# A decoder layer on one core: attention's start, its stacked operands and the expert prologue in another order

## The chip, the core and the metric

The kernel runs on one core of a Trainium2 chip. A core has five engines that run side by side, each with an in-order queue of its own: TensorE (PE: matmuls, also used with an identity to turn tiles), VectorE (DVE), ScalarE (ACT), GpSimd (POOL) and SyncE (SP, which here only issues DMAs). They meet through semaphores: an instruction waits until a counter has a value, and the ones queued behind it on the same engine wait too. The metric is the device time in microseconds.

## The reference, cut to what matters

Input x is 8 batches x 256 tokens x 512. Three sublayers follow one another, each with a residual and a layernorm:

```python
x = layernorm(x + attn(x, w_qkv, w_proj))          # 16 heads of 32, causal
x = layernorm(x + xattn(ctx, ctx, x, ssm_kernel, D, 8))   # causal convolution of k*v, gated with q
x = layernorm(x + ffn(x, router_w, wg, wu, wd, sg, su, sd))
# attn: both products with quantised operands
#   w -> clip(round(w / mean|w|), -1, 1) * mean|w|      x -> round(x * 127 / max|x of the token|)
# ffn: gates = softmax(x @ router_w.T), top 2 of 8 experts (width 352), normalised;
#   silu(x @ wg[e]) * (x @ wu[e]) @ wd[e] for the two, plus a shared expert of twice that width on every token
```

## The kernel before, in words

**Attention, 0 to 362 us.** VectorE sums the absolute weights (`wsum`, L474) as four 1 MB chunks land, three of `w_qkv` and one of `w_proj`; TensorE adds the sums over partitions; VectorE rounds the four chunks to ternary (L486 to L488); TensorE turns them (L655), ScalarE copies them to `wT`. Each batch of x is rounded to integers (`quantize`, L502 ff.), turned and multiplied by the weights (`qkv`, L681, L688). `scale_qk` (L522) gives the scaled q and k as `real`, ScalarE writes their upper part `hi`, POOL the remainder in place of `real`. The scores need a product of three terms (high x high, high x low, low x high), which one matmul of 96 rows makes if the parts lie stacked: `qst` and `kst` hold, per head, three groups of 32 partitions. Parts that already lie on the right partitions are copied there by ScalarE (`copy_piece`), the rest is moved by 20 DMAs per batch: `stack` on SP (six `qst<-hi`, six `kst<-hi`, two `qst<-real`) and `stack_low` on POOL (two and four of `real`). Row group j is the 32 partitions from which a head's q and k come; a head's place in the stacks is its group and its column, and the heads run in an order that crosses the groups.

Softmax needs the row maxima first: `scores_for_max` (L705 ff.) makes the scores of all 16 heads, `row_max` (L531) reduces them on VectorE, TensorE turns the result (`turn_max`, L717), and SP puts it as a row under `qst` (`max_row`), so that the second scores come out with the maximum subtracted. Batches overlap: while batch b's scores and values are made, the queues hold the maximum scores of b+1 and the products of b+2. Before each batch's maximum scores TensorE waits for all its stacks:

```python
if h == 0:
    pe.wait_ge(s_stack[e], stacked(b, e, STACK))
    pe.wait_ge(s_low[e], stacked(b, e, LOW))
    pe.wait_ge(stack_copy, 4 * (b + 1))
```

**Convolution, 362 to 537 us**, untouched: Toeplitz matmuls (L1079).

**Experts, 537 to 1146 us.** The prologue turns the convolution's output back (`turn_conv`, L1774), adds it to x (L1553), takes the layernorm (statistics L1556, scales L1562 to L1572, ScalarE's normalise L1447) in groups of `LG2` = 4 token tiles, turns each chunk of 256 tokens (`turn_tokens`, L1785), splits it into high (`high_rows`, L1441) and low parts (`low_rows`, L1647), and makes the router's logits (`logits`, L1817; turned back by `turn_logits`, L1826). Every float32 product is made as three: high x high, low x high, high x low.

Then come jobs of 256 rows: `gate_and_up` (L1862, three parts f of 24 matmuls), `hidden` rows on ScalarE and VectorE (L1468, L1656, L1472, L1658), `down` (L1881, 18 matmuls), which TensorE makes one job late. The first eight jobs run the two shared units over the chunks of `FIRST` = [6, 7, 0, 1]; then 23 routed jobs, whose rows are scattered by expert to a buffer in HBM and read back (`xrow`, turned at L1793); then the shared units over chunks 2 to 5. The routed jobs need the list of slots: `choose` (top two experts, on VectorE, L1579 to L1604) behind job 0, TensorE's `prefix` and VectorE's `place` (L1610 to L1635) behind job 1, POOL's 32 scatters (L1399) and SP's loads of `xrow` (L1326). The order of every queue is written out by hand: `passes(job, after={0: choose, 1: place})` on VectorE.

## Time and profile before

| | |
|---|---|
| median of 3 runs | 1152.47 us (1149.67 to 1153.33) |
| profiled execution | 1147.78 us |
| its span, first to last instruction | 1146.0 us |
| TensorE busy | 1011.9 us, 88% of the span |
| VectorE, ScalarE, GpSimd busy | 756.9, 485.8, 309.8 us |
| mean granted TensorE clock | 0.945 |

In slices of 28.65 us, in tenths (9 is 90% or more):

```profile
PE   1679888988884999997659999999999999999995
...
DVE  6546776777555699998853523666666666665666
...
PEclk9869998899886999998859999999999999999998
```

A digit of PE under 9 is a slice in which TensorE waited; PEclk is the clock that it was granted. A row of a timeline reads: start, duration, engine, line of the kernel, operation, tiles out<-in, count, and in brackets the idle time before it and what ended it.

### The profile page before, as it was taken

The page shows a single profiled execution, that of the slowest core. Times are in us where ns is not written, and L with a number is a line of the kernel's source. Part 1 is how long each engine was busy: PE and PEld are TensorE (multiplying, and loading weights), DVE is VectorE, ACT ScalarE, POOL GpSimd, SP SyncE. Part 2 cuts the span into 40 slices and gives each one's busy share as a digit, 9 for nine tenths or more (in the row PEclk, how much of TensorE's full clock was granted, in tenths as well). Part 3 has the DMA queues.
Part 4 walks back from the last instruction along what each step waited for, and adds up shares of the span by engine and source line. Part 5 has one row for each costly group of instructions (what it writes and reads, how often), then busy time and mean ns, then how long its engine had stood idle before and what let it go on. Part 6 is the DMA issues. An engine that isn't in the chain of part 4 may idle for free.

```text
span 1146.0 us, 19809 instructions
## 1 busy us (share of the span) xinstructions
PE 1011.9 (88%) x7048; PEld 878.6 (77%) x7064; DVE 756.9 (66%) x1494; ACT 485.8 (42%) x776; POOL 309.8 (27%) x465
## 2 busy tenths in 40 slices
PE   1679888988884999997659999999999999999995
PEld 1467666766663877776538999999999999999994
DVE  6546776777555699998853523666666666665666
ACT  1536565655551200000443212565655655653322
POOL 1432122321230577775430460000000000004332
PEclk9869998899886999998859999999999999999998
DMA  8341235333501244444200453577777777664433
GB/s 295 90 96 40 59 93 130 83 84 96 129 2 45 69 133 134 134 134 143 76 0 1 171 201 105 173 242 248 237 237 235 233 241 226 225 210 130 137 112 110
DMA packets 82363, 158.60 MB, mean 138 GB/s; under 512 B 7576, under 2 KB 35352, under 8 KB 82304
## 3 DMA queue, kind: packets, MB, share of 16 engines
q1 hardware_dynamic: 74880, 134.73, 37.8%
q0 software_dynamic: 7424, 23.08, 6.6%
q8 instruction: 38, 0.62, 0.2%
q14 instruction: 21, 0.17, 0.0%
HBM read 99.89 MB, written 36.78 MB: 119 GB/s over the span
## 4 chain that ended last, share of the span: by engine, by line
PE 47%; DVE 4%; issue 1%; ACT 1%; POOLq 0%; ACTq 0%
PE psum L1862 28%; PE psum L1881 13%; PE psum L1793 2%; PE psum L1817 1%; PE psum L1785 1%; DVE stats L1556 1%; DVE xs L1553 1%; PE psum L1826 0%; PE psum L1774 0%; DVE got L1685 0%; DVE xs L1690 0%; DVE n L1569 0%; DVE ve L1562 0%; DVE xl L1647 0%; ACT xs L1462 0%
## 5 line engine op out<-in xcount | busy, mean ns | idle before, releaser
L1079 PE MATMUL psum<-kv,toep 128*128 128x288 f32 x640 | 155.4, 406 | 0.8 <-ACT cT L977 0.8
L1079 PEld LDWEIGHTS psum<-kv,toep 128*128 128x128 f32 x640 | 121.5, 190 | 34.5 <-ACT cT L977 1.0
L1408 POOL DMA_INDIRECT got<-yg,slot_i x32 | 32.3, 1008 | 404.1 <-DMA yg<-yout 361.1
L1862 PE MATMUL psum<-xh,wh_g 128*128 128x256 f32 (+1 forms) x468 | 134.2, 287 | 0.0
L1862 PE MATMUL psum<-xl,wh_u 128*128 128x256 f32 (+1 forms) x468 | 131.8, 282 | 0.0
L1862 PE MATMUL psum<-xl,wh_g 128*128 128x256 f32 (+1 forms) x468 | 131.4, 281 | 0.0
L1862 PE MATMUL psum<-xh,wl_u 128*128 128x256 f32 (+1 forms) x468 | 131.4, 281 | 0.0
L1862 PE MATMUL psum<-xh,wh_u 128*128 128x256 f32 (+1 forms) x468 | 131.3, 281 | 0.0
L1862 PE MATMUL psum<-xh,wl_g 128*128 128x256 f32 (+1 forms) x468 | 131.0, 280 | 0.0
L1472 ACT ACTIVATE hh<-hr 128x256 fp32r<-128x256 f32 (+1 forms) x117 | 48.9, 418 | 149.5 <-DVE hr L1656 149.5
L1656 DVE TENSOR_TENSOR hr<-sil,psum 128x256 f32<-128x256 f32 (+1 forms) x117 | 48.7, 416 | 72.4 <-ACT sil L1468 72.4
L531 DVE TENSOR_REDUCE cx<-psum 128x3 f32<-128x384 f32 x128 | 67.0, 555 | 41.5 <-PE psum L709 39.0
L1468 ACT ACTIVATE sil<-psum 128x256 f32<-128x256 f32 (+1 forms) x117 | 43.9, 375 | 117.4 <-PE psum L1862 115.8
L1881 PE MATMUL psum<-wh_d,hh 128*128 128x512 f32 (+1 forms) x234 | 92.0, 393 | 0.0
L1881 PE MATMUL psum<-wh_d,hl 128*128 128x512 f32 (+1 forms) x234 | 92.0, 393 | 0.0
L1881 PE MATMUL psum<-wl_d,hh 128*128 128x512 f32 (+1 forms) x234 | 91.0, 389 | 0.0
L1658 DVE TENSOR_TENSOR hl<-hr,hh 128x256 fp32r<-128x256 f32 (+1 forms) x117 | 49.6, 424 | 58.3 <-ACT hh L1472 58.3
L1862 PEld LDWEIGHTS psum<-xh,wh_g 128*128 128x128 f32 (+1 forms) x468 | 84.1, 180 | 1.6
L1862 PEld LDWEIGHTS psum<-xl,wh_g 128*128 128x128 f32 (+1 forms) x468 | 84.0, 179 | 1.4
L1862 PEld LDWEIGHTS psum<-xh,wl_u 128*128 128x128 f32 (+1 forms) x468 | 84.4, 180 | 0.0
L1862 PEld LDWEIGHTS psum<-xh,wl_g 128*128 128x128 f32 (+1 forms) x468 | 84.3, 180 | 0.0
L1862 PEld LDWEIGHTS psum<-xh,wh_u 128*128 128x128 f32 (+1 forms) x468 | 84.0, 179 | 0.0
(251 smaller groups left out, 2471.6 us busy)
## 6 DMA issues: line engine op xcount, KB each, us to landing
stg_g<-in_wg SPq DMA_DIRECT2D x23, 704.0 KB, 4.4
stg_u<-in_wu SPq DMA_DIRECT2D x23, 704.0 KB, 4.3
xg<-zero SPq DMA_DIRECT2D x32, 368.0 KB, 3.9
stg_d<-in_wd SPq DMA_DIRECT2D x23, 512.0 KB, 3.9
xrow<-xg SPq DMA_DIRECT2D x23, 512.0 KB, 5.2
yg<-yout SPq DMA_DIRECT2D x23, 512.0 KB, 4.9
toep<-krow SPq DMA_DIRECT2D x32, 256.0 KB, 3.4
qst<-hi SPq DMA_DIRECT2D x48, 128.0 KB, 2.4
```

The lines of the kernel that those rows point to most:

```text
L531: ins = nc.vector.tensor_reduce(cx[:, :, r], psum[:, 7 - h % 2, 0:N + P].rearrange("p (a n) -> p a n", n=P), X, ALU.max)
L1079: ins = mm(psum[:, 4 * e + lb, :].rearrange("p (b n) -> p b n", n=YROW)[:, :, 0:PAIRN], toep[e][:, d], kv[e][:, mb * B:(mb + 1) * B, :], s ...
L1408: nc.gpsimd.indirect_dma_start(out=got[i % 2][:, t, w, :], out_offset=None, in_=yg_rows, in_offset=bass.IndirectOffsetOnAxis(slot_i[:, w, ...
L1468: nc.scalar.activation(sil[0:w, f, :], psum[0:w, f, 0:J], ACT.Silu).then_inc(sil_ready, 1)
L1472: nc.scalar.activation(hh[j.e][0:w, f, :], hr[0:w, f, :], ACT.Copy).then_inc(hh_ready, 1)
L1553: tt(xs[:, u, :], xs[:, u, :], conv_out_bank(u), ALU.add).then_inc(res2, 1)
L1556: ins = nc.vector.bn_stats(stats2[:, u, :], xs[:, u, :])
L1656: tt(hr[0:w, f, :], sil[0:w, f, :], psum[0:w, f, J:2 * J], ALU.mult).then_inc(hr_ready, 1)
L1658: tt(hl[j.e][0:w, f, :], hr[0:w, f, :], hh[j.e][0:w, f, :].bitcast(F32), ALU.subtract).then_inc(hl_ready, 1)
L1793: ins = nc.tensor.transpose(psum[:, TR + t, k * P:(k + 1) * P], xrow[e][:, t, k * P:(k + 1) * P], ident[:])
L1862: ins = mm(psum[0:w, f, i * J:(i + 1) * J], ww[j.wp][i][:, k, f0:f0 + w], xx[j.xe][:, k, :], start=(k == 0 and ww is wh and xx is xh), sto ...
L1881: ins = mm(psum[:, DN + t, :], aa[j.e][0:w, f, t * P:(t + 1) * P], ww[j.wp][2][0:w, f, :], start=(f == 0 and aa is hh and ww is wh and (al ...
```

## The change

Three parts, each a new order of instructions that are mostly the same.

1. *Attention's start.* Two batches of x instead of one are loaded ahead of the rest of the weights. The mean of `w_qkv` is taken without waiting for `w_proj`, whose chunk is summed, rounded and turned after batch 1's products. Batch 0 is rounded between the sums. Batch 0's maximum scores and their reduction (`row_max`) stand in front of batch 1's scaling, its maximum row in front of batch 1's stacks; batch 1's copied pieces move into batch 0's softmax. `kst`'s two buffers change places, so batch 0's stacks don't lie over the raw weights.
2. *Stacks by halves.* Heads run in the order of their places; the 20 DMAs of a batch are issued by row group j, with one semaphore for groups 0 and 1 and one for 2 and 3; the maximum scores wait for the first half at head 0, for the second at head 8. SP waits for all of `hi` first. The loads of ctx wait for the stacks ahead of them.
3. *Prologue by chunks.* Groups of two tiles instead of four; `FIRST` = [0, 6, 7, 1]; the six parts of the first two jobs' `gate_and_up` (both on chunk 0) stand between the turning and the logits of the other chunks. Three buffers for the turned chunks. `choose` stands behind the prologue, `prefix` and `place` behind job 2; chunk 1's rows are summed in place, and one turning of a chunk is left out.

```diff
+        kst = [sb(f"kst{i}", [P, H, N], F32R) for i in (1, 0)][::-1]
...
-        STACK = 16 * (4 * (HG - 1) + 2)
-        LOW = 16 * (2 * HG - 2)
+        STACK = [16 * 7, 16 * 7]
+        LOW = [16 * 2, 16 * 4]
+        SHIFTS = [(qst, 0, 0), (qst, 0, 2), (kst, NG, 0), (kst, NG, 1)]
...
-            sp.dma_start(xs[:, 0:TB, :], x_tok[:, 0:TB, :]).then_inc(s_x[0], 16)
+            sp.dma_start(xs[:, 0:2 * TB, :], x_tok[:, 0:2 * TB, :]).then_inc(s_x[0], 16)
             for i in range(1, WT // WCH):
                 sp.dma_start(wraw[:, i * WCH:(i + 1) * WCH, :], wqkv_v[:, i * WCH:(i + 1) * WCH, :]).then_inc(s_w[i], 16)
             sp.dma_start(wraw[:, WT:WALL, :], wproj_v).then_inc(s_w[WT // WCH], 16)
-            sp.dma_start(xs[:, TB:NT, :], x_tok[:, TB:NT, :]).then_inc(s_x[1], 16)
+            sp.dma_start(xs[:, 2 * TB:NT, :], x_tok[:, 2 * TB:NT, :]).then_inc(s_x[1], 16)
...
-                if not (isinstance(b, int) and b < 2):
+                if b >= 2:
                     sp.wait_ge(st_ps, PAIRS * (b - 1))
-                if isinstance(b, int) and b < 2:
+                if b == 1:
                     sp.wait_ge(s_wT, WALL // 2)
                 hif = hi[:].bitcast(F32)
-                for n, g0, dst, at in ((OG // 4, 0, qst, 0), (OG // 4, 0, qst, 2), (OG // 2, NG, kst, 0), (OG // 2, NG, kst, 1)):
-                    sp.wait_ge(hi_ready, OG // 2 * b + n)
-                    for j in range(HG):
+                sp.wait_ge(hi_ready, OG // 2 * b + OG // 2)
+                for j in range(HG):
+                    rows = slice(DH * j, DH * (j + 1))
+                    for dst, g0, at in SHIFTS:
                         if j != at:
-                            sp.dma_start(stack_rows(dst, e, at, j), hif[DH * j:DH * (j + 1), g0:g0 + NG, :]).then_inc(s_stack[e], 16)
-                sp.wait_ge(lo_ready, OG // 2 * b + OG // 4)
-                for j in range(2):
-                    sp.dma_start(stack_rows(qst, e, 1, j), real[DH * j:DH * (j + 1), 0:NG, :]).then_inc(s_stack[e], 16)
+                            sp.dma_start(stack_rows(dst, e, at, j), hif[rows, g0:g0 + NG, :]).then_inc(s_stack[e][j // 2], 16)
+                    if j < 2:
+                        sp.wait_ge(lo_ready, OG // 2 * b + OG // 4)
+                        sp.dma_start(stack_rows(qst, e, 1, j), real[rows, 0:NG, :]).then_inc(s_stack[e][j // 2], 16)
...
+            max_row(0, 0)
             stack(1, 1)
-            max_row(0, 0)
...
+                stack_done(sp, b + 2)
+                low_done(sp, b + 2)
                 sp.dma_start(cin[:, at + 1:at + 1 + each, :], ctx_tok[:, at:at + each, :]).then_inc(s_cin, 16)
...
-                for dst, n, g0, at, first in ((qst, OG // 4, 0, 1, 2), (kst, OG // 2, NG, 2, 0)):
-                    pool.wait_ge(lo_ready, OG // 2 * b + n)
-                    for j in range(first, HG):
-                        nc.gpsimd.dma_start(out=stack_rows(dst, e, at, j), in_=real[DH * j:DH * (j + 1), g0:g0 + NG, :]).then_inc(s_low[e], 16)
+                for j in range(HG):
+                    rows = slice(DH * j, DH * (j + 1))
+                    if j == 0:
+                        pool.wait_ge(lo_ready, OG // 2 * (b + 1))
+                    nc.gpsimd.dma_start(out=stack_rows(kst, e, 2, j), in_=real[rows, NG:2 * NG, :]).then_inc(s_low[e][j // 2], 16)
+                    if j >= 2:
+                        nc.gpsimd.dma_start(out=stack_rows(qst, e, 1, j), in_=real[rows, 0:NG, :]).then_inc(s_low[e][j // 2], 16)
...
-                    if p < 4 and not (isinstance(b, int) and (b == 0 or b == B - 1)):
+                    if p < 4 and b < B - 1:
                         copy_piece(b + 1, 1 - e, p)
...
+            for i in range(WT // 2):
+                weights_out(i)
+            columns_in(0)
+            high_in(0)
+            values_in(0, 0)
+            copy_piece(0, 0, 0)
+            copy_piece(0, 0, 1)
+            columns_in(1)
+            copy_piece(0, 0, 2)
+            copy_piece(0, 0, 3)
+            values_in(1, 1)
+            for i in range(WT // 2, WALL // 2):
+                weights_out(i)
             max_columns(0)
+            high_in(1)
...
+            weight_sums(0)
             quantize(0)
+            weight_sums(1)
+            link(weight_sums(2))
+            weight_mean(0, slice(0, WT))
+            values_scale(0)
             quantize_out(0)
+            for i in range(WT // WCH):
+                ternary(i)
+            quantize(1)
+            dve.wait_ge(xT_ps, 1)
+            quantize_out(1)
             scale_qk(0, 0)
-            quantize(1)
-            quantize_out(1)
+            link(weight_sums(WT // WCH))
+            weight_mean(1, slice(WT, WALL))
+            ternary(WT // WCH)
+            row_max(0, range(PAIRS))
             scale_qk(1, 1)
-            row_max(0, range(PAIRS))
...
+                    if h % (H // 2) == 0:
+                        half = h // (H // 2)
+                        pe.wait_ge(s_stack[e][half], stacked(b, STACK[half]))
+                        pe.wait_ge(s_low[e][half], stacked(b, LOW[half]))
+                        pe.wait_ge(stack_copy, 4 * b + 3 + half)
                     if h == 0:
-                        pe.wait_ge(s_stack[e], stacked(b, e, STACK))
-                        pe.wait_ge(s_low[e], stacked(b, e, LOW))
-                        pe.wait_ge(stack_copy, 4 * (b + 1))
-                        pe.wait_ge(v_sb, TB * (b + 1) if not (isinstance(b, int) and b == 0) else 2 * TB)
+                        pe.wait_ge(v_sb, TB * (b + 1) if b else 2 * TB)
...
+            weight_total(0)
+            for i in range(WT // 2):
+                turn_weights(i)
             qkv(0)
             qkv(1)
+            weight_total(1)
+            for i in range(WT // 2, WALL // 2):
+                turn_weights(i)
             scores_for_max(0, 0, range(PAIRS))
+            pe.wait_ge(s_wT, WALL // 2)
             turn_max(0)
...
-        FIRST = [NA - 2, NA - 1, 0, 1]
+        FIRST = [0, NA - 2, NA - 1, 1]
...
-        LG2 = 4
+        LG2 = JT
...
             def acc_row(c, t):
 
-                if c in FIRST:
+                if c in FIRST[:-1]:
                     return acc[:, JT * FIRST.index(c) + t, :]
                 return xs[:, JT * c + t, :]
 
             def conv_out_bank(u):
-                return psum[:, u % 3, :]
+                return psum[:, u % 5 if u < 8 else DN + u % 2, :]
+
+            def conv_out_last(u):
+                return u - 5 if u < 10 else u - 2
...
+                            high_rows(j.x + 1, j.xn)
                         if f < 2 and j.next_gu:
                             high_part(j.wset + 1, 1 - j.wp, f)
                         if f == 2 and j.own_d:
@@ -1484,31 +1542,38 @@
                             act.wait_ge(s_y, 16 * prev.c)
                         nc.scalar.activation(yout[:], psum[:, DN:DN + JT, :], ACT.Copy).then_inc(y_copied, 1)
...
+                high_rows(0, router_buffer(0))
                 normalise(1)
-                high_rows(2, 0)
-                logits_out(0)
-                high_rows(3, 1)
-                logits_out(1)
                 high_part(1, 1, 0)
+                gated(j0, 0)
+                rows_and_logits(1)
                 high_part(1, 1, 1)
+                gated(j0, 1)
+                rows_and_logits(2)
+                gated(j0, 2)
+                rows_and_logits(3)
                 high_part(1, 1, 2)
-                normalise(2)
-                high_rows(4, 0)
-                logits_out(2)
-                high_rows(5, 1)
-                logits_out(3)
-                normalise(3)
-                high_rows(6, 0)
-                logits_out(4)
-                high_rows(7, 1)
-                for c in range(5, NA):
-                    logits_out(c)
-                passes(job, after={0: exponentials})
+                gated(j1, 0)
+                rows_and_logits(4)
+                gated(j1, 1)
+                rows_and_logits(5)
+                gated(j1, 2)
+                rows_and_logits(6)
+                rows_and_logits(7)
+                logits_out(7)
+                exponentials()
+                passes(job, after={})
                 rounds(act, job)
...
+                j0, j1 = job_first(0), job_first(1)
+                conv_rows(0)
+                variance(0)
+                conv_rows(1)
                 scales2(0)
-                add_conv(2)
+                variance(1)
...
+                variance(3)
+                for f, hidden_rows in enumerate([(j0, 0), (j0, 1), (j0, 2), (j1, 0), (j1, 1), (j1, 2)]):
+                    hidden(*hidden_rows)
+                    low_chunk(f + 1)
+                    if f + 4 < NA:
+                        conv_rows(f + 4)
+                    if f + 3 < NA:
+                        scales2(f + 3)
+                    if f + 4 < NA:
+                        variance(f + 4)
+                low_chunk(7)
+                choose()
+                passes(job, after={2: place})
...
-                for u in range(12):
+                def turn_chunk(c):
+                    turn_tokens(c, c)
+
+                j0, j1 = job_first(0), job_first(1)
+                for u in range(8):
                     turn_conv(u)
-                turn_tokens(0, 0)
-                turn_tokens(1, 1)
-                for u in range(12, 15):
-                    turn_conv(u)
-                logits(0)
-                turn_tokens(2, 2)
-                logits(1)
-                turn_logits(0)
-                turn_tokens(3, 3)
-                turn_conv(15)
-                for c in range(2, NA):
-                    logits(c)
-                    turn_logits(c - 1)
-                    if c + 2 < NA:
-                        turn_tokens(c + 2, c + 2)
-                passes(job, after={1: prefix})
+                turn_chunk(0)
+                turn_conv(8)
+                turn_conv(9)
+                for f, part in enumerate([(j0, 0), (j0, 1), (j0, 2), (j1, 0), (j1, 1), (j1, 2)]):
+                    if f < 3:
+                        pe.wait_ge(res2, 5 + f + 1)
+                    gate_and_up(*part)
+                    turn_chunk(f + 1)
+                    logits(f)
+                    if f:
+                        turn_logits(f - 1)
+                    if 1 <= f < 4:
+                        turn_conv(2 * f + 8)
+                        turn_conv(2 * f + 9)
+                turn_chunk(7)
+                logits(6)
+                turn_logits(5)
+                down(j0)
+                logits(7)
+                turn_logits(6)
+                passes(job, after={2: prefix})
```

## Rows read from the trace of the kernel before

**Rows 1.** Windows: span, busy of PE, PEld, DVE, ACT, POOL, clock, DMA, GB/s

```profile
102.80:318.60 215.80, 188.76 (x1658) 148.92 (x1668) 154.64 (x357) 127.52 (x204) 57.09 (x71) 0.95 0.39 94
...
537.00:634.35 97.35, 67.22 (x428) 57.08 (x429) 56.57 (x133) 39.01 (x57) 25.36 (x15) 0.79 0.07 23
```

**Rows 2.** Chain of waits, expert prologue: start us, us, what

```profile
577.42 3.01 DVE n L1569
...
582.27 2.73 PE psum L1817 x12
...
606.98 1.56 PE psum L1817 x12
...
629.77 4.13 PE psum L1881 x18
...
647.01 2.86 PE psum L1862 x24
```

**Rows 3.** Timeline of VectorE, attention's start: start us, us, what, [idle before]

```profile
16.13 2.29 DVE L474 TENSOR_REDUCE wsum<-wraw 128x4 f32<-128x2048 f32 x1 [0.43 <-DMA wraw<-in_w_proj]
...
19.82 1.29 DVE L486 TENSOR_SCALAR wraw<-wraw,wscale 128x2048 f32<-128x2048 f32 x1
...
34.70 1.21 DVE L502 TENSOR_REDUCE amax<-xs 128x2 f32<-128x1024 f32 x1
```

**Rows 4.** Timeline of TensorE, start

```profile
40.56 5.01 PE L681 MATMUL psum<-xqT,wT 128*128 128x256 bf16 x32 [0.16 <-ACT xqT L376]
...
63.53 0.22 PE L705 MATMUL psum<-mask_s,identb 128*128 128x128 bf16 x1 [2.63 <-ACT vx L387]
```

**Rows 5.** Waits of TensorE, 110 to 340: who, for what: us, count, longest

```profile
PE psum L705 <- DMA qst<-real: 11.5, 6, 2.7
```

**Rows 6.** Timeline of TensorE, batches 1 to 6

```profile
102.76 0.38 PE L717 MATMUL psum<-ident,cx 128*16 128x128 f32 x2
...
122.43 0.23 PE L705 MATMUL psum<-mask_s,identb 128*128 128x128 bf16 x1 [1.37 <-DMA qst<-real]
...
136.88 0.38 PE L717 MATMUL psum<-ident,cx 128*16 128x128 f32 x2
...
192.53 0.23 PE L705 MATMUL psum<-mask_s,identb 128*128 128x128 bf16 x1 [2.74 <-DMA qst<-real]
...
318.64 0.38 PE L717 MATMUL psum<-ident,cx 128*16 128x128 f32 x2
```

**Rows 7.** Windows of 2 us within batch 3

```profile
194.00:196.00 2.00, 2.00 (x14) 2.00 (x14) 1.44 (x4) 0.00 (x0) 0.00 (x0) 0.50 0.01 5
```

**Rows 8.** Timeline of SP's queue, stacks of batch 1

```profile
108.15 3.71 SPq L249 DMA_DIRECT2D qst<-hi  x6
...
117.82 1.43 SPq L252 DMA_DIRECT2D qst<-real  x2
```

**Rows 9.** VectorE by line, prologue: count, busy us, mean ns, idle before

```profile
L1553 DVE TENSOR_TENSOR xs<-xs,psum 128x512 f32<-128x512 f32 x16 | 10.2, 680 | 5.7 <-PE psum L1774 5.7
L1647 DVE TENSOR_TENSOR xl<-psum,xh 128x512 fp32r<-128x512 f32 x16 | 10.1, 683 | 17.2 <-ACT xh L1441 17.2
L1556 DVE BATCH_NORM_STATS2 stats<-xs 128x6 f32<-128x512 f32 x16 | 9.9, 677 | 0.0
...
L1658 DVE TENSOR_TENSOR hl<-hr,hh 128x256 fp32r<-128x256 f32 (+1 forms) x6 | 2.5, 424 | 2.9 <-ACT hh L1472 2.9
```

**Rows 10.** Timelines around the list of slots: VectorE, SP's queue, TensorE

```profile
622.93 0.28 DVE L1579 TENSOR_REDUCE t<-psum 128x16 f32<-128x128 f32 x1
...
634.45 2.91 DVE L1613 TENSOR_TENSOR before_t<-before_t,psum 128x8 f32<-128x8 f32 x15 [0.70 <-PE psum L1833]
...
643.09 0.18 DVE L1635 CAST slot_i<-slot_f 128x32 int32<-128x32 f32 x1
...
686.09 0.90 SPq L1326 DMA_DIRECT2D xrow<-xg  x2
...
702.10 1.03 PE L1793 MATMUL psum<-ident,xrow 128*128 128x128 f32 x8
```

More of the change, by code:

```diff
@@ L94, in build @@
         qs = sb("qs", [P, TB])
-        vinv = sb("vinv", [P, TB])
+        vinv = [sb(f"vinv{i}", [P, TB]) for i in range(2)]
+        wsum = sb("wsum", [P, WALL])
+        wtot = sb("wtot", [P, 2])
+        wscale = sb("wscale", [P, 2])
         xqT = sb("xqT", [P, KC, N], BF16)
@@ L172, in build @@
         st_ps = sem("st_ps")
-        s_stack = [sem("s_stack0"), sem("s_stack1")]
-        s_low = [sem("s_low0"), sem("s_low1")]
+        s_stack = [[sem(f"s_stack{e}{half}") for half in range(2)] for e in range(2)]
+        s_low = [[sem(f"s_low{e}{half}") for half in range(2)] for e in range(2)]
         stack_copy = sem("stack_copy")
@@ L205, in bankbf, with turn_bank, stacked, stack_done @@
             return psum[:, k, :].bitcast(BF16)
-        def stacked(b, e, each):
-            return each // 2 * b + each - each // 2 * e
+        def turn_bank(i):
+            return i if i < WT // 2 else 4 + i - WT // 2
+        def stacked(b, each):
+            return each * (b // 2 + 1)
+        def stack_done(eng, b):
+            for half in range(2):
+                eng.wait_ge(s_stack[b % 2][half], stacked(b, STACK[half]))
+        def low_done(eng, b):
+            for half in range(2):
+                eng.wait_ge(s_low[b % 2][half], stacked(b, LOW[half]))
         def all_batches(batch):
@@ L1114, in build @@
         got.append(sb("got1", [P, JT, 2, C]))
-        xh = [sb(f"xh{i}", [P, KC, J], F32R) for i in range(2)]
-        xl = [sb(f"xl{i}", [P, KC, J], F32R) for i in range(2)]
-        acc = sb("acc", [P, len(FIRST) * JT, C])
+        lg = sb("lg", [P, NT, E])
+        ex = sb("ex", [P, NT, E])
+        gates = sb("gates", [P, NT, E])
+        keys = sb("keys", [P, NT, E])
+        rest = sb("rest", [P, NT, E])
+        one1 = sb("one1", [P, NT, E])
+        one2 = sb("one2", [P, NT, E])
+        both = sb("both", [P, NT, E])
+        slots = sb("slots", [P, NT, E])
+        before_t = sb("before_t", [P, NT, E])
+        end_yT = mark_t + 4 * LB * B * N
+        assert where[0] <= end_yT
+        where[0] = end_yT
+        sil = sb("sil", [P, NF, J])
+        hr = sb("hr", [P, NF, J])
+        hh = [sb(f"hh{i}", [P, NF, J], F32R) for i in range(2)]
+        hl = [sb(f"hl{i}", [P, NF, J], F32R) for i in range(2)]
+        xh = [sb(f"xh{i}", [P, KC, J], F32R) for i in range(3)]
+        xl = [sb(f"xl{i}", [P, KC, J], F32R) for i in range(3)]
+        acc = sb("acc", [P, (len(FIRST) - 1) * JT, C])
         stats2 = sb("stats2", [P, NT, 6])
@@ L1128, in build @@
         rtl = sb("rtl", [P, KC, E], F32R)
-        lg = sb("lg", [P, NT, E])
-        ex = sb("ex", [P, NT, E])
-        gates = sb("gates", [P, NT, E])
-        keys = sb("keys", [P, NT, E])
-        rest = sb("rest", [P, NT, E])
-        one1 = sb("one1", [P, NT, E])
-        one2 = sb("one2", [P, NT, E])
-        both = sb("both", [P, NT, E])
-        slots = sb("slots", [P, NT, E])
-        before_t = sb("before_t", [P, NT, E])
         count = sb("count", [P, E])
@@ L1553, in add_conv, with variance @@
                         tt(xs[:, u, :], xs[:, u, :], conv_out_bank(u), ALU.add).then_inc(res2, 1)
+                def variance(g):
+                    tiles = range(LG2 * g, LG2 * (g + 1))
                     for u in tiles:
@@ L1672, in job @@
                 def job(j, prev):
-                    if j:
-                        hidden(j)
+                    for f in range(NF if j else 0):
+                        hidden(j, f)
+                        if f == 0 and j.turns:
+                            low_rows(j.x + 1, j.xn)
+                        if f < 2 and j.next_gu:
+                            low_part(j.wset + 1, 1 - j.wp, f)
+                        if f == 2 and j.own_d:
+                            low_part(j.wset, j.wp, 2)
                     if j and prev and prev.kind == "m" and prev.u == 1:
```

284 lines of the change are left out of this document (132 added, 152 removed).

## The prediction

> **What bounds the kernel now.** I read the page first (busy shares, slices), then the windows by stage, the chain of waits, TensorE's waits, and the timelines of the stages that the change touches. From 634.35 on TensorE leaves no gap: the chain there is a plain succession of matmuls (4.13 for a down product of 18, 2.86 for a third of a gate and up product) until 1115 [rows 2]. So an edit pays by what it takes out before that point, or costs by a gap that it opens behind it. In batches 1 to 6 (102.76 to 318.64) TensorE is busy for 188.76 of 215.80 us at a clock of 0.95; in the expert prologue (537 to 634.35) for 67.22 of 97.35 at 0.79 [rows 1]. No other engine passes 155 of 215.8 or 57.1 of 97.35 there, so both stages are chains of hand-overs. The sum is made against the profiled 1147.78 (span 1146.0 and 1.8 around it), 4.7 under the median of 1152.47.
>
> **The attention's start.** Now VectorE sums all four weight chunks, each waiting for its landing (2.29 + 0.43 = 2.72 apart), the last from 16.13; the mean costs 1.40 (18.42 to 19.82); four ternary roundings run from 19.82 to 34.70, 3.72 each [rows 3]; only then is x quantised, and the first product starts at 40.56 [rows 4]. After: the third chunk's sum stands at 13.41, 1.36 later for the 512 KB of x that go ahead (half a landing), so it ends at 17.06; mean 1.40, rounding x about 0.8, three ternaries 11.16: 30.4. The rest to the first product took 5.86 and loses the quantising behind the ternaries; I take 4.3, so 34.7, 5.9 earlier. Two batches of products then end at about 51.5; TensorE waits there for the projection's sum, mean and ternary (1 + 3.72) and turns it (1.9, an estimate from the copies' rate): maximum scores start near 58 instead of 63.53 [rows 4], 5.5 earlier. They no longer stand behind batch 1's scaling and stacks. Batch 0's softmax takes over four copies of batch 1 on ScalarE (about 1 us of it not hidden). Net **-4.5**; ends 0 (the projection's turn stands in the way for as long as it saved) and -6.
>
> **Stacks by halves.** TensorE starts the maximum scores of each of the batches 1 to 6 with a wait for the last copy of the stacks: 11.5 us in six waits [rows 5]. The first issue of batch 1's stacks is at 108.15, SP's last two start at 117.82 [rows 8], the last of 20 copies ends the wait at 122.43 after 1.37 of idle [rows 6]: 14.2 from first issue to all landed. After: SP waits for all four high parts instead of the first two and starts, by my estimate, 1.7 later, at 109.8; twelve issues took 9.67 (108.15 to 117.82), 0.81 each [rows 8], so seven of its fourteen are out at 115.4. Now the last issue ends at 119.25 and all is landed 3.2 later; I allow 4 for half 0: 119.4; TensorE is ready at 122.43 - 1.37 = 121.06, so half 0 is there. Half 1 lands at about 124.0 (109.8 + 14.2) and is wanted at head 8, 6 later: 127.0. Both waits go, with a slack of 1.6 and 3.0. What is late next is VectorE's reduction per head, which runs beside the matmuls now as then. POOL's queue loses a wait in front of the low parts of q and gains one for all four; the ctx loads wait for the stacks to land and stand before nothing that is late. A batch without its wait: 34.12 (102.76 to 136.88) - 1.37 = 32.75. In batch 3 the wait was 2.74 [rows 6], and right behind it the granted clock was 0.50 (its lower level, 1.2 GHz) [rows 7]; batch 1 after its 1.37 I take as undisturbed. Six batches at 32.75 make 196.5 against 215.88: **-19.4**, of it 11.5 the waits and 7.9 the clock. Ends: -10 (half 1 or the reductions take half of the waits, the clock stays lost in places) and -21.
>
> In a sentence apart, the Trainium skill (DMA: Bandwidth & Descriptors, Issuing engines are not separate DMA queues) says that DMAs of any issuing engine run on the same 16 DMA engines and interleave. The order of issue would then promise nothing on the order of landing; no row of before separates the halves. What that would give is the slower rival below.
>
> **The prologue by chunks.** Now all sixteen conv tiles are normalised in groups of four, the logits of eight chunks run one after the other, and only behind them (the last but one from 606.98) comes the first gate product. A chunk's logits took 2.73 for twelve matmuls at 582.27 and 1.56 at 606.98: the lower clock first, the upper later; ahead of 582.27 the chain goes through VectorE, one step of the scales alone 3.01 [rows 2]. After: the 72 + 72 gate and up matmuls of the first two jobs (six parts of 2.86) are put between the chunks. The loop's period per chunk is VectorE's: hidden 0.42 + 0.48 wait + 0.42 = 1.32; low rows 2 x 0.63, conv rows 2 x 0.64, together 2.5; scales about 0.98; variance 1.6 (two statistics of 0.62 and two small steps) [rows 9]; hand-overs 0.7 (the hidden rows' wait is in its 1.32): 7.1. TensorE's share in it is 2.86 + 1.56 logits [rows 2] + 0.87 turning (the eight turns of 702.10 took 1.03 with their latency [rows 10]) and, estimated from the size of these, 0.5 for the logits' turning and 0.8 for two conv tiles: 6.6, less. The first part can start when chunk 0's low rows are done, about 558.8 (an estimate: conv tiles come from about 542; VectorE's order then has three conv rows of 1.3, two variances of 1.6 and two scales of 1.0 ahead of chunk 0's low rows of 1.3, some 10.4; normalising, turning and high rows, about 1.6, 1.8 and 1.0, stand only partly beside these, and the hand-overs between four engines make the rest). Six periods: 601.4; chunk 7's turn, high rows, low rows 3.2, in their shadow logits; the down product 4.13, two logits and turns 2 x 1.8: 610. TensorE was at the lower clock for the first part after its long wait; that part, its turning and its logits take 5.3 more at half: the third job starts at about **615** against 634.35 (the stage's edge) [rows 1]: -19.3. One turning of a chunk (0.87) goes, one of logits (0.54) comes. Ends: -23 (no cold clock) and 0 (below).
>
> **The list of slots.** Here the change pays back. Now the choice of experts is made from 622.93 to about 630, beside the gates, the placing from 634.45 for 8.8 right behind the first down product, and the slots are cast at 643.09, 8.7 after the third job's start. Scatters, and rows gathered back: SP issues them at 686.09, landed 4.0 later, 47.0 after the cast; TensorE wants them at 702.10, 12 later [rows 10]. After, relative to the third job's start S: choice from S + 3.5 to S + 10.5 (its logits are turned only there), hidden rows 3.8, sum into the accumulator 1.3, placing 9.6: cast at S + 25.2, rows landed at S + 72.2. TensorE arrives at S + 67.75 - 0.87 + 0.54 = S + 67.4. So 4.8 of idle which did not exist, and by batch 3's 2.74 an idle of that length costs the clock: 2.5 for the job's remaining 48 matmuls (0 to 5.7, all of them at half): **+7.3**; ends 0 and 12.
>
> **Sum.** -4.5 - 19.4 - 19.3 + 7.3 = -35.9: 1147.78 - 35.9 = 1111.9, and on the median 1152.47 - 35.9 = 1117.
>
> **Rivals.**
> *Only half of the waits go* (half 1 lands late, or VectorE's reductions per head take the place). For it: half 1's landing at 124.0 is reckoned with SP alone, and POOL's copies share the way. Against it: the slack of 3.0. -10 instead of -19.4: 1126.
> *The prologue's loop is longer.* VectorE's step of the scales stood 3.01 [rows 2] while POOL worked; there are now eight such steps instead of four. If each period is 2.4 longer: 6 x 2.4 = 14: 1131.
> *TensorE stays at the lower clock through the prologue*, as it did at 582.27 [rows 2]: 13.2 per chunk instead of 7.1, six times, is +36.6, less the 5.3 counted: 1148. Against it: at 606.98 it had come back while TensorE worked.
> *The halves do not land apart* (slower). All 20 copies share the DMA engines: half 0 lands with half 1, at 124.0; TensorE idles 2.97 in each batch, longer than batch 3's 2.74, and falls to the lower clock in each of them, as in batch 3: about 40.8 a batch (32.75 + 2.97 + 5.1; the 5.1 is an estimate: most of the 7.9 above fell to batch 3), 6 x 40.8 = 244.9 instead of 215.88, +29.0; with the other terms (-4.5 - 19.3 + 7.3 = -16.5) +12.5: 1165. It decides if half 0 of batch 1 lands after 123.8 (121.06 + the idle of 2.74 that cost the clock). Against it: half 0's issues end some 4 us before half 1's.
> *Better than forecast*: the timed runs lose the clock less than the profiled one does, and the list is not late: under 1104.
>
> **How the numbers follow.** Forecast (1104 to 1126) 0.58; half of the waits 0.13; longer loop 0.12; low clock 0.05; halves not apart 0.06; better 0.06. The likeliest: 1117. The range 1104 to 1137 holds the first three, 0.83. About 0.3% is what a measurement of this kernel tells from no change: the first three and the last are faster, 0.89, and a part of the low clock's 0.05; within 0.3% 0.04; slower 0.07.
>
> **What would show it.** First product near 34.7 and first maximum scores near 58. No wait over 1 us on the stacks in batches 1 to 6, batches of 33 at clock 1.00. Third job near 615 - 23.9 = 591 on the new span. A new wait of TensorE for the gathered rows, some 4.8 us, 67 after that. Wrong would be: waits of 3 us in each batch (the halves), a chunk period over 9 (VectorE), a stage clock under 0.8 in the prologue, or S unchanged.

## The result and the profile after

The median goes from 1152.9 to 1110.45 us (four runs each; after 1109.5 to 1113.6), a ratio of 0.964 with a 95% interval of 0.9611 to 0.9669. Forecast were 1117, 1104 to 1137. The profiled execution takes 1109.7 (span 1107.9), 38.1 under the profiled one of before; the forecast was made against that and said 35.9.

Where it came from, from the timelines of TensorE in both traces (us). A batch's mark is the start of TensorE's turning of its maxima (`turn_max`, L717 before, L768 after), and its time runs from there to the next mark:

| stretch | before | after | saved | forecast |
|---|---|---|---|---|
| start to batch 1's mark | 102.76 | 98.83 | 3.9 | 4.5 |
| batches 1 to 6 | 215.88 | 196.17 | 19.7 | 19.4 |
| from there to the prologue (last batch, convolution) | 223.55 | 222.54 | 1.0 | 0 |
| prologue to the third job | 92.16 | 74.02 | 18.1 | 19.3 |
| behind the third job: the wait for the first routed rows, and the clock behind it | | | -4.7 | -7.3 |

The windows of after that answer to [rows 1] (start and end, span, then busy time of PE, PEld, DVE, ACT, POOL, the granted clock, DMA share, GB/s):

```profile
98.83:295.00 196.17, 179.64 (x1659) 141.38 (x1669) 153.65 (x358) 127.62 (x204) 56.42 (x72) 1.00 0.41 104
517.54:591.56 74.02, 58.65 (x419) 51.83 (x419) 57.32 (x125) 34.72 (x53) 25.50 (x16) 0.89 0.10 30
```

The batches' clock is 1.00 now, not 0.95, and TensorE's busy time is 9 us less for the same matmuls: that part of the gain is the clock alone. In the prologue VectorE is busy for 57.32 of 74.02 us; in the window of [rows 1], which begins 5.19 us ahead of the prologue's first matmul, it was 56.57 of 97.35. A second profile of the changed kernel has the six batches in 196.15 us as well, but its first mark at 100.57: there the start saves 2.2 us, not 3.9.

TensorE's timeline at the marks of [rows 4] and [rows 6]; the six batches are now alike, 32.70 each:

```profile
37.55 4.11 PE L731 MATMUL psum<-xqT,wT 128*128 128x256 bf16 x32 [0.28 <-ACT xqT L398]
...
58.53 0.31 PE L757 MATMUL psum<-mask_s,identb 128*128 128x128 bf16 x1
...
98.83 0.38 PE L768 MATMUL psum<-ident,cx 128*16 128x128 f32 x2
131.51 0.38 PE L768 MATMUL psum<-ident,cx 128*16 128x128 f32 x2
...
295.00 0.38 PE L768 MATMUL psum<-ident,cx 128*16 128x128 f32 x2
...
662.34 1.25 PE L1876 MATMUL psum<-ident,xrow 128*128 128x128 f32 x8 [2.36 <-DMA xrow<-xg]
```

The largest of TensorE's waits between 98 and 296 (who, for whom: total, times, longest); the one of [rows 5] for the stacks is no longer among them:

```profile
PE psum L757 <- DVE cx L568: 4.4, 6, 0.7
PE psum L731 <- ACT xqT L398: 4.1, 6, 0.7
PE psum L783 <- ACT aT L427: 3.7, 6, 0.6
```

What takes its place is VectorE's reduction per head, 0.7 once in a batch: small, and it was there before (3.4 us in five waits, the longest 0.7).

### The profile page after: what moved, and what is told of

The parts are those of the page before. It is cut to its first block, busy times and chain, and to the rows that moved or that the text cites. A ratio compares the mean times of both kernels' runs of the same rounds, so it can differ in the third digit from the quotient of the medians.

```text
span 1107.9 us, 19853 instructions
## 1 busy us (share of the span) xinstructions
PE 992.4 (90%) x7042; PEld 865.9 (78%) x7058; DVE 771.0 (70%) x1517; ACT 483.1 (44%) x775; POOL 311.8 (28%) x469
## 4 chain that ended last, share of the span: by engine, by line
PE 39%; DVE 8%; POOL 3%; issue 2%; ACT 1%; DMA 1%; POOLq 0%; ACTq 0%
PE psum L1946 24%; PE psum L1961 12%; POOL xg L1453 3%; PE psum L1876 2%; DVE hl L1725 1%; DVE stats L1623 1%; DVE xs L1617 1%; DVE xl L1714 1%; PE psum L1868 1%; DVE n L1635 0%; DVE hr L1723 0%; ACT hh L1526 0%; DVE got L1752 0%; ACT xh L1495 0%; DMA xrow<-xg 0%
## 5 line engine op out<-in xcount | busy, mean ns | idle before, releaser
L1725 DVE TENSOR_TENSOR hl<-hr,hh 128x256 fp32r<-128x256 f32 (+1 forms) x117 | 57.8, 494 | 58.4 <-ACT hh L1526 58.4
L1946 PEld LDWEIGHTS psum<-xl,wh_u 128*128 128x128 f32 (+1 forms) x468 | 83.9, 179 | 0.0
```

What stands on the lines that cost most here:

```text
L1725: tt(hl[j.e][0:w, f, :], hr[0:w, f, :], hh[j.e][0:w, f, :].bitcast(F32), ALU.subtract).then_inc(hl_ready, 1)
L1946: ins = mm(psum[0:w, f, i * J:(i + 1) * J], ww[j.wp][i][:, k, f0:f0 + w], xx[j.xe][:, k, :], start=(k == 0 and ww is wh and xx is xh), sto ...
```

## The experiments

### Attention alone, experts alone

The halves of the file are independent: one kernel has the new attention with the old experts, one the reverse.

> Attention of after (its start and the stacks by halves), the expert stage of before. In the profiled executions the attention's two parts give 24.65 us up to the start of the expert prologue (542.19 to 517.54). But the timed medians differ by 42.4 where the profiled executions differ by 38.1. Theory 1: the missing 4.3 lies in the stack waits, which cost before the clock in more batches in its timed runs than in the profiled one: then this kernel is 28 to 30 us under before, about 1124, and its own runs lie close together. Rival: the 4.3 lies in the prologue (lower clock there): then 24 to 25 under before, about 1128.

> Attention of before, the expert stage of after (prologue by chunks, list of slots later). By the profiles: third job 18.2 earlier against the prologue's start, list of slots 4.8 later, so 13.4 under before: 1139.5. Theory 1 (the rest of the gain is the attention's): 13 to 14 under before, with the spread of before's runs. Rival (the rest is the prologue's): 17 to 18 under, 1135. A third way: the interleaving pays only because the stage starts with another clock behind it, then the two single changes don't add up to 42.

Measured: attention alone 1126.4 (ratio 0.979, 0.9755 to 0.9829), experts alone 1135.8 (0.987, 0.9832 to 0.9916), against 1149.3 for before in eleven runs. The product of the ratios is 0.967; the changed kernel, run again beside others, gave 1112.4 and 0.9665 (0.9633 to 0.9696).

> The changed kernel again, beside the three that follow, for their common reference: 1109 to 1114.

So the two parts add up, to 36.6 us in this longer series (22.9 and 13.5 alone). Attention alone stayed under what either theory expected of it (28 to 30, or 24 to 25), and experts alone came out as expected (13.4): the missing 4.3 us did not come back in either part. By their intervals alone (19.7 to 28.2 and 9.7 to 19.3) the single changes would not exclude it. Over all series before's runs spread from 1142 to 1159 with a median of 1150, the changed kernel's ten from 1109.5 to 1114.3; the first four of before, 1149.7 to 1154.5, lay in the upper part of theirs.

### The stacks: order of issue and wait by halves

Two edits, each alone and both, undo the part of the stacks in the changed kernel. One lets TensorE wait for everything at head 0:

```diff
-                    if h % (H // 2) == 0:
-                        half = h // (H // 2)
-                        pe.wait_ge(s_stack[e][half], stacked(b, STACK[half]))
...
+                    if h == 0:
+                        stack_done(pe, b)
+                        low_done(pe, b)
```

The other issues by operand again:

```diff
-                for j in range(HG):
-                    rows = slice(DH * j, DH * (j + 1))
-                    for dst, g0, at in SHIFTS:
+                for dst, g0, at in SHIFTS:
+                    sp.wait_ge(hi_ready, OG // 2 * b + (OG // 4 if g0 == 0 else OG // 2))
+                    for j in range(HG):
...
```

> After, with one edit: TensorE waits at head 0 for both halves of the stacks instead of one half at head 0 and one at head 8; the order of issue stays by row group. Theory (the halves are what removes the wait): in batch 1 TensorE is ready at 117.06, SP's last issue ends at 118.19 and lands some 2.7 later, 120.9: waits of 3 to 4 us come back in each of six batches, with the lower clock behind most of them: 20 to 50 us slower than after, 1130 to 1160. Rival (the new order of issue alone brings all copies in time): no wait over 1 us, within 5 us of after.

> After, with the 20 copies of a batch issued by operand as before (two parts of q, two of k, then the low parts), but counted by halves, and TensorE still waits for half 0 at head 0 and half 1 at head 8. Theory (the order of issue makes half 0 land early): half 0 holds a low part of q, which is now SP's last issue, so half 0 lands with the last copy, as before: waits of 1.4 to 2.7 us in six batches and the clock lost behind some: 11 to 20 us slower than after, 1122 to 1130. Rival (copies interleave on the DMA engines anyway, waiting at head 8 for a half is what matters): within 3 us of after.

> After with the stacks as before: the 20 copies issued by operand, and TensorE waits for all of them at head 0; the attention's new start and the prologue by chunks stay. Theory (half 0 by operand lands with the last copy, so the wait by halves alone is worth nothing): as the kernel with copies by operand and waits by halves, within 4 us of it, 13 to 17 us over after, and against before the start and the prologue alone: 2.9 and 13.5 under it, about 1133. Rival (waiting by halves is worth something even with the old order): 5 us or more slower than that one, 1132 to 1140 beside 1127.

| median us (ratio to before) | one wait at head 0 | waits by halves |
|---|---|---|
| issued by operand | 1129.9 (0.981) | 1127.1 (0.9805) |
| issued by row group | 1161.1 (1.011) | 1112.4 (0.9665) |

The two kernels issued by operand cannot be told apart (0.9762 to 0.9858 and 0.976 to 0.985), so waits by halves alone are worth nothing that the intervals show. The new order without them makes the kernel slower than before (1.0067 to 1.0159); its 1161.1 lies a little beyond the 1130 to 1160 expected. Its wait for the stacks between 75 and 345:

```profile
PE psum L755 <- DMA kst<-hi: 22.0, 7, 4.5
```

Two of the seven in TensorE's timeline:

```profile
129.93 0.22 PE L755 MATMUL psum<-mask_s,identb 128*128 128x128 bf16 x1 [2.88 <-DMA kst<-hi]
...
168.27 0.22 PE L755 MATMUL psum<-mask_s,identb 128*128 128x128 bf16 x1 [2.85 <-DMA kst<-hi]
```

The window of its batches 1 to 6, with the columns of [rows 1]:

```profile
108.76:343.90 235.14, 203.02 (x1659) 162.36 (x1669) 156.63 (x359) 127.51 (x204) 59.24 (x76) 0.88 0.35 87
```

It is 235.14 instead of 196.17, of it 17.5 in the six waits (22.0 less the 4.5 of the wait in batch 0), the rest mostly at a clock of 0.88: TensorE is busy for 23.4 us more with the same matmuls. By row group the last copies are issued later: SP waits for all four high parts, so that its first issue stands 7.1 after the mark at 98.83 (5.4 before, [rows 6] and [rows 8]), and its last issue ends 19.4 after it (16.5 before), as the issuing itself takes 1.1 longer. SP's queue in the changed kernel:

```profile
105.97 0.51 SPq L265 DMA_DIRECT2D qst<-hi  x1
...
109.69 0.59 SPq L268 DMA_DIRECT2D qst<-real  x1
...
116.96 1.23 SPq L265 DMA_DIRECT2D kst<-hi  x2
```

The first half is all issued at 110.28, TensorE is ready at 117.06; the second half's last issue ends at 118.19. By the semaphores' updates in the trace the first half had all landed 15.0 to 16.0 us after the mark in each of the six batches, the second 21.0 to 22.7; TensorE was ready 18.2 after it in batch 1. The order pays only together with the wait that uses it. With copies by operand and waits by halves the first half's last copy is again SP's last issue, and the wait of [rows 5] is back:

```profile
PE psum L754 <- DMA qst<-real: 11.7, 7, 3.2
```

The kernel with both undone also shows that the length of an idle does not fix what it costs. Four of its batches as windows:

```profile
135.69:172.73 37.04, 33.10 (x280) 26.20 (x278) 26.75 (x63) 21.27 (x34) 8.99 (x11) 0.91 0.30 73
209.84:243.76 33.92, 30.29 (x280) 23.56 (x278) 26.38 (x63) 21.26 (x34) 8.97 (x11) 1.00 0.44 110
243.76:280.06 36.30, 33.38 (x281) 26.15 (x279) 26.68 (x63) 21.27 (x34) 8.99 (x11) 0.91 0.40 103
280.06:314.49 34.43, 30.29 (x281) 23.57 (x279) 23.11 (x52) 21.27 (x34) 12.03 (x16) 1.00 0.43 109
```

The waits in front of the maximum scores in the last two of them:

```profile
263.20 0.23 PE L752 MATMUL psum<-mask_s,identb 128*128 128x128 bf16 x1 [1.13 <-DMA qst<-real]
...
300.03 0.23 PE L752 MATMUL psum<-mask_s,identb 128*128 128x128 bf16 x1 [1.67 <-DMA qst<-real]
```

After 1.13 us of idle the batch lost the clock and took 36.30, after 1.67 it kept it and took 34.43; the batch of 33.92, with a wait of 1.16, kept it too. That fits the spread of before: of the eleven runs beside the first four experiments the slowest two (1156.7 and 1154.6) had a mean granted clock of 0.937, the fastest (1142.4) 0.948.

### The new wait for the routed rows

One edit: in the eighth job the turning of the routed rows stands behind part 2 instead of part 0, on TensorE, ScalarE and VectorE.

```diff
+            def turn_at(j):
+                return NF - 1 if isinstance(j.n, int) and j.n == FIRST_R - 1 else 0
...
-                        if f == 0 and j.turns:
+                        if f == turn_at(j) and j.turns:
                             turn_next(j)
```

> After, with one edit: in the eighth job the first routed rows are turned behind the third part of the gate and up products instead of the first, and ScalarE's and VectorE's splitting of them moves with it; 4.13 us of the down product still lie between it and the first routed job. Theory: in after TensorE came to that turning 68.4 us after the third job's start, the rows landed at 70.8: 2.4 of idle, and the turning and 48 matmuls after it ran 1.74 longer at the lower clock. Two parts later TensorE comes at 74.1: idle and clock loss go, 4 to 5 us faster than after, about 1106. Rival (the wait moves on to the splitting, which has only the down product as cover): 0 to 2 us faster.

Measured: 1107.1, 5.3 under the changed kernel in the same series. The wait for the rows is gone, and what is left behind it is one of 0.33:

```profile
665.46 1.03 PE L1879 MATMUL psum<-ident,xrow 128*128 128x128 f32 x8
...
670.98 0.39 PE L1949 MATMUL psum<-xh,wh_g 128*128 128x256 f32 x1 [0.33 <-DVE xl L1717]
```

### GpSimd beside VectorE in the prologue

In the changed kernel VectorE sets the chunk's period, as forecast, but two periods are 9.1 to 9.2 us and the undisturbed ones 6.6 to 6.8. In its chain of waits the difference is one step of the hidden rows, which takes 0.42 elsewhere:

```profile
542.69 3.37 DVE hl L1725
546.06 1.20 DVE xl L1714 x2
547.26 1.19 DVE xs L1617 x2
549.31 1.21 DVE stats L1623 x2
551.80 3.45 DVE hl L1725
...
568.66 1.29 DVE xl L1714 x2
569.95 1.19 DVE xs L1617 x2
572.00 1.21 DVE stats L1623 x2
```

GpSimd's timeline of the same kernel:

```profile
542.62 3.16 POOL L1427 TENSOR_TENSOR wl_g<-stg_g,wh_g 128x1408 fp32r<-128x1408 f32 x1
...
551.73 3.24 POOL L1427 TENSOR_TENSOR wl_u<-stg_u,wh_u 128x1408 fp32r<-128x1408 f32 x1
```

The step stands for just as long as GpSimd's subtraction runs. The edit makes GpSimd wait until the step is done; waits on the scales of groups 0 and 1 and on the last hidden step move three others in the same way.

```diff
                 rstd_guess(3)
+                pool.wait_ge(hl_ready, 1)
                 low_part(1, 0)
                 rstd_guess(4)
+                pool.wait_ge(hl_ready, 2)
                 low_part(1, 1)
...
```

> After, with one edit: GpSimd's six subtractions for the low parts of the experts' weights in the prologue wait until VectorE has done the step which they held up (the scales of groups 0 and 1, the hidden rows of parts 1, 2 and 6), so that they lie beside VectorE's steps that read PSUM or take statistics. Theory: VectorE's steps with both operands in SBUF stand while such a subtraction runs (a hidden-row step of 0.42 took 3.37, 3.45, 2.59, scales' steps of 0.16 took 2.81, 2.02 and 1.21: 13.8 us in all), the ones with a PSUM operand don't. VectorE sets the period, so the third job starts 7 to 11 us earlier: about 1101. Rival 1 (VectorE isn't what bounds the loop, TensorE with its lower clock is): 0 to 3 us. Rival 2 (the steps stood for another reason than GpSimd's instruction): no change.

> Both edits together, the late turning of the first routed rows and GpSimd's subtractions behind the steps they held up. If they are independent their gains add: 11 to 16 us under after, 1095 to 1099. If the list of slots becomes later against the third job (its start relative to the jobs is the same, so it should not), less.

Measured: 1101.4, 11.0 under the changed kernel, and 1097.0 with the late turning, 15.4 under it (ratio to before 0.954, 0.9512 to 0.9575). In the chain of the kernel with GpSimd's edit alone the hidden step no longer shows, and the periods are 7.0 and 6.8; the row of the second period and the third job's start:

```profile
547.57 1.29 DVE xl L1719 x2
548.86 1.19 DVE xs L1622 x2
550.05 0.37 DVE n L1640
551.19 1.21 DVE stats L1628 x2
...
554.59 1.29 DVE xl L1719 x2
...
561.35 1.29 DVE xl L1719 x2
...
582.68 3.05 PE psum L1951 x24
```

GpSimd's subtraction ran at 547.16 to 550.38 there, beside steps on PSUM; the scales' step `n` of 0.37, 0.15 elsewhere, ended with it. Two other steps of the scales still stood (1.76 at 527.58 and 1.02 at 534.09, where 0.17 is usual). From the prologue's start to the third job it is 64.0 us instead of 74.0. VectorE's waiting, 13.7 us on six steps of the changed kernel, is shown as a cost of 10.

### A memset in the start

The first product came at 37.55, not at 34.7. VectorE's and GpSimd's timelines of the changed kernel:

```profile
26.44 1.28 DVE L521 TENSOR_SCALAR wraw<-wraw,wscale 128x2048 f32<-128x2048 f32 x1
27.76 4.50 DVE L522 TENSOR_SCALAR wraw<-wraw 128x2048 f32<-128x2048 f32 x1
32.29 1.23 DVE L523 TENSOR_SCALAR wtern<-wraw 128x2048 bf16<-128x2048 f32 x1
```

```profile
26.62 4.55 POOL L361 MEMSET kst<- 1x4096 f32 x1
```

The change put the row of ones of the first k stack (one partition of 4096 values) here; in the kernel before it ran at 52.48, behind the ternary rounding. Two edits move it ahead of `kin`, the second also behind the first weight chunk's landing:

```diff
+            pool.wait_ge(s_const, 11)
+            pool.wait_ge(s_w[0], 16)
+            nc.gpsimd.memset(kst[0][KS:KS + 1].bitcast(F32), 1.0).then_inc(ones_row, 1)
+            pool.wait_ge(ones_row, 1)
             nc.gpsimd.memset(kin[:, 0:P], 0.0).then_inc(k_ready, 1)
```

> After, with one edit: GpSimd fills the row of ones in the first batches' k stack (a memset of 4.55 us) at 5.7 us, in front of its wait for the convolution's kernel row, instead of at 26.62 behind it. Theory: in after the second step of VectorE's third ternary rounding, 1.23 elsewhere, took 4.50 because it stood beside this memset (26.62 to 31.17), and that is why the first product came at 37.55 instead of the 34.7 forecast; at 5.7 VectorE makes sums, which don't stand. First product 3.3 earlier, at 34.3, and the time 2 to 3.5 us under after: about 1109. Rival (the memset is not the cause, or the gain is lost again in the wait for the projection's weights, whose mean TensorE makes behind batch 1's products): within 1 us of after.

> After with the three edits: the row of ones early, the late turning of the first routed rows, GpSimd's subtractions behind the steps they held up. Independent gains of 3, 5 and 9 to 10: 1093 to 1096, under the 1097 of the last two together.

> The three edits, with the row of ones filled behind the landing of the first weight chunk (at about 6.7) instead of at 5.6. With the row at 5.61 VectorE's copy of the identity stood beside it (3.62 instead of 0.23), the first ternary rounding began at 20.70 instead of 19.00, and half of the gain went back: first product 35.97. Theory (VectorE's copies and scalings stand beside GpSimd's memset, its sums and maxima don't): now the memset lies beside the first sum and the maximum over x, the copy takes 0.23 again, rounding starts at 19.0, the first product at 34.2 to 34.4, and the time is 1 to 2 us under the three edits before: 1093 to 1095. Rival (the sum stands too): no gain, the rounding again later than 20.

Measured: the row alone, without the second wait, 1108.2 (1107.4 to 1112.1; the changed kernel 1110.45 and 1112.4 in its two series). Only half of what was expected of the first product: 35.97, since VectorE's copy of the identity now stood beside the memset:

```profile
5.58 3.62 DVE L506 CAST identb<-ident 128x128 bf16<-128x128 f32 x1 [5.58 <-POOL mask_s L323]
9.23 2.29 DVE L509 TENSOR_REDUCE wsum<-wraw 128x4 f32<-128x2048 f32 x1
```

With the second wait the memset runs at 6.46 beside the first sum, which takes its 2.29 all the same:

```profile
5.59 0.23 DVE L507 CAST identb<-ident 128x128 bf16<-128x128 f32 x1 [5.59 <-POOL mask_s L323]
6.45 2.29 DVE L510 TENSOR_REDUCE wsum<-wraw 128x4 f32<-128x2048 f32 x1 [0.63 <-DMA wraw<-in_w_qkv]
```

The first product is at 34.11 then:

```profile
34.11 3.67 PE L733 MATMUL psum<-xqT,wT 128*128 128x256 bf16 x32 [0.52 <-ACT xqT L400]
```

The three edits together make 1095.6 (0.953, 0.9487 to 0.9564), with the second wait 1094.4 (0.951, 0.9487 to 0.9526). The profiles show the step at the first product, 3.4 us in all (37.55 to 34.11). Less of it arrives: the first mark comes at 97.18 to 98.53 in the three profiles with the row moved and at 98.64 to 100.82 in the six with the same attention without, 1.7 earlier in the mean. The times show none of it for certain: 0.964 (0.9601 to 0.968) for the row alone beside the changed kernel's 0.9665, and 0.953 and 0.951 beside 0.954. The scaling step takes 4.50 in all of those six, with the memset beside it, and 1.23 in the three. So the memset is the cause of the late first product, while the rival that the gain is lost again behind it stays open in part.

## Why the prediction held, and where it did not

**What bounds it.** Held: TensorE is without a gap from the third job on but for the new wait, and the saving ahead of it arrived at the end.

**The start.** The first product was missed by 2.9 (34.7 against 37.55). The step that failed is "three ternaries 11.16": they took 14.4, for the memset that the change moved beside them. The list of what is moved left GpSimd's queue out at this point. The maximum scores nevertheless began at 58.53 (58 forecast), as the two batches of products and the projection's weights took 21.0 instead of the 23.3 that I had put there: two misses of opposite sign. Batch 0 itself is 1.07 longer (40.30 against 39.23), where the forecast has "about 1" for the copies; in the second profile it is 41.75, and that the copies are the cause is not shown. Part of what the start saves may need the other part: with the order of issue and the wait as before a wait of 1.3 comes in batch 0, and the first mark is at 102.00, against 98.83 and 100.57. No run has the start alone.

**The stacks.** Held in its size (19.7 for 19.4; 32.70 per batch for 32.75) and roughly in its parts: 10.5 less idle and 9.1 less busy time at the higher clock, where the forecast had 11.5 and 7.9. Half 0 came with more slack than thought (3.2 for 1.6 in batch 1), since its last issue ended at 110.28, 11.4 after the mark; the forecast's 115.4 would be 12.6. The slower rival's mechanism exists: with everything waited for at head 0 the time is 1161 where that rival said 1165, with waits of 2.7 to 3.1 for its 2.97. Its condition was not met: the halves land apart, half 0 at 15.0 to 16.0 after the mark and half 1 at 21.0 to 22.7. The rule which I had set beside it, from the Trainium skill (DMA: Bandwidth & Descriptors, Issuing engines are not separate DMA queues), that all DMAs interleave on the same engines, did not keep what was issued earlier from landing earlier here: six batches without a wait. Not foreseen was that the length of an idle does not decide on the clock: 1.13 lost it, 1.67 kept it.

**The prologue.** The saving, 18.1 for 19.3, and the first part's start (533.67, forecast 558.8 less the 24.65 saved ahead, 534.2) held, but what lies between came right by two misses that cancel. The step that failed is the loop, "six periods" of 7.1 or 42.6 us: from the first part's start to the end of chunk 6's low rows it took 48.5 (533.67 to 582.17). Undisturbed periods are 6.6 to 6.8, under the 7.1; those with GpSimd beside a hidden step are 9.1 and 9.2, and a third such step stood for 2.59. The rival of the longer loop had put a price on this cause (2.4 a period, for the scales' steps); it came true in two periods of six and part of a third, and mostly on the hidden rows. The other miss is the 5.3 for the lower clock: none of it came, as the first part, its turning and its logits ran at a granted clock of 1.00 and took 5.2 (533.67 to 538.86).

```profile
533.67 0.36 PE L1946 MATMUL psum<-xh,wh_g 128*128 128x256 f32 x1 [0.78 <-issue]
```

The terms behind the loop (3.2, 4.13, 2 x 1.8) add up to 10.9, where the forecast's 610 has room for 8.6; measured are 9.4 (582.17 to 591.56). So the sum is right in part by luck.

**The list of slots.** The wait came where it was forecast but is mis-sized: 2.4 for 4.8, and 1.7 for 2.5 of clock. The slots were cast at 615.57, 24.0 behind the third job's start instead of 25.2, and TensorE came at 68.4 instead of 67.4. Of the 4.7 lost behind the third job, 2.4 are the wait, 1.7 the clock and 0.7 this later arrival (67.75 before).

**The sum.** 35.9 forecast, 38.1 in the profiles, 36.6 in the longest series, 42.4 between the first medians. The 1117 is over both measured medians. Over the 1112.4 it is 4 to 5: 0.7 by the terms, the rest because it was taken from a median of 1152.47, where before gave 1149.0 in that series (1149.0 to 1151.9 in all later ones). Over the 1110.45 it is 6 to 7, all of it in the gain of 42.4 itself, which the longer series does not repeat.

## What to carry to other kernels

A set of transfers that is waited for as a whole can be issued in the order of use and waited for by parts, but only both together pay: alone the waits by parts gave nothing that the intervals show, and the order alone cost 31 us. When work is interleaved, write down for each moved GpSimd instruction which VectorE steps stand beside it: sums, maxima, statistics and steps with a PSUM operand passed, copies, scalings and steps with two SBUF operands stood for the whole of it. And a wait that is opened by moving work forward can often be closed by moving its consumer back to where other work covers it, which gave 5 us for three changed conditions.

## What the runs showed of the hardware

A memset of GpSimd on a single partition (4.55 us) held up a VectorE scaling over 128 partitions by 3.27 us (4.50 against 1.23), and at 5.6 a copy of 0.23 by 3.4; the sum of 2.29 and the maximum over x (1.22) beside it were not held. The memset seems to have waited in its turn: it took 3.51 at 5.61 and at 6.46, but 4.55 at 26.62, where a scaling had begun at 26.44 and took its usual 1.28. GpSimd's subtraction held up subtractions of VectorE with both operands in SBUF (3.37 and 3.45 for 0.42), while the low rows and the additions with one operand in PSUM (1.29 and 1.19 for two) and the statistics (1.21 for two) ran beside it as elsewhere. The Trainium skill (SBUF — State Buffer, Who interferes with whom) says that VectorE and GpSimd share one pair of ports as an exclusive lock for a whole instruction, and that an instruction of VectorE with at most one SBUF input outside its two-port modes doesn't contend. The trace agrees for the sums (2.29 beside the memset as elsewhere), the steps with a PSUM operand and the two-operand steps (3.37 for 0.42), and for the copies and scalings (3.62 for 0.23, 4.50 for 1.23) if those ran in such a mode, which no run here shows.

An idle of 1.13 us cost a batch 2.4 us of clock (36.30 against 33.92 after an idle of 1.16) where one of 1.67 cost nothing, in one execution. With everything waited for at head 0 a batch with a wait of 2.70 took 40.50 against 32.70, 5.1 beyond the wait. A wait's price here has to be taken as its length and, at times, 2 to 5 us more.
